# Row statistics from TensorE, lambda powers from Exp and Sin, and an output that is zeroed first

### What does this kernel compute?

```python
xn = layernorm(x)                                   # x: 16384 rows of 1024
# state-space branch, on u = layernorm(xn) * gamma + beta
Lambda = -exp(LR) + 1j * exp(LI)                    # 64 states
C = (CR + 1j * CI) * (exp(Lambda) - 1.0) / Lambda
K = einsum('hn,nl->lh', C, exp(Lambda[:, None] * pos)).real
y = irfft(rfft(u, 2L) * rfft(K, 2L))[:L] + D * u
# expert branch, on xn
scores = xn @ gate_w.T                              # top two of 8, softmax with jitter masks
for e in range(8):
    h = silu(xn @ w1[e].T) * (xn @ w3[e].T)         # 1024 -> 4096
    out += w_tok[:, None] * (h @ w2[e].T)           # 4096 -> 1024
result = x + y + out
```

### What was edited?

1. Row statistics of the own tiles: before, VectorE takes mean and variance of 16 row tiles, loaded for it alone, in units 0 to 30 of expert 0, and those of the 5 gathered tiles ahead of it. After, the gate matrix gets a column of 1/1024 that gives the mean, ScalarE squares the transposed tokens in place, and 32 more float32 matmuls sum the squares. Scale and bias then travel through the token lists, which becomes a second list step ahead of expert 0.
2. The powers 0 to 128 of lambda come from one Exp and two Sin instructions on 129 columns, not from a doubling loop.
3. The output is first filled with zeros from SBUF (16 writes of 512 KB, two after every fourth up unit), not with a copy of x. VectorE adds x to the state-space result (`y_take`), from the row tile that is there for the state-space branch anyway; ScalarE's `y_evac` is gone.
4. Row tiles have 3 buffers instead of 2. The prefix starts at unit 24 (was 56), own tiles start every 21 or 22 units from unit 106 (was every 16 from 144), and the second gather comes after block 5 (was 14).
5. Up unit 0 waits for two transposed tiles, not for five; for expert 0 VectorE takes them from PSUM. The last half of the last expert's down product goes row tile by row tile.

```diff
-G_STAT = 0
-G_PRE = 56
-G_OWN = 144
+NX = 3
+
+
+G_PRE = 24
+
+
+def own_start(j):
+    return 64 * ((j + 5) // 3) + 21 * ((j + 5) % 3)
+
+
+OWN_AT = {own_start(j): j for j in range(NOWN)}
...
+        def row_free(c):
+
+            if NPT <= c < NPT + NOWN:
+                s.wait_ge(S["ye"], c - NPT + 1)
             else:
-                j = c - 16 - NPT
-                src = d_xown[j * T:(j + 1) * T, :]
+                s.wait_ge(S["xn"], c + 1)
+
+        s.wait_ge(S["yz"], 1)
+        for c in range(NPT + NOWN):
+            if c >= NX:
+                row_free(c - NX)
+            if c < NPT:
+                src = d_x[(NFAR + c) * T:(NFAR + c + 1) * T, :]
+            else:
+                src = d_xown[(c - NPT) * T:(c - NPT + 1) * T, :]
             s.dma_start(out=xrow(c), in_=src).then_inc(xr_done(c)[0], 16)
-            if c < 16:
-
-                s.dma_start(out=d_out[c * T:(c + 1) * T, :], in_=d_xown[c * T:(c + 1) * T, :]
-                            ).then_inc(S["base"], 16)
-        s.wait_ge(S["base"], 16 * 16)
+            if c < 8:
+
+                s.wait_ge(S["up"], 4 * c + 2)
+                for k in range(2):
+                    r0 = (2 * c + k) * T
+                    s.dma_start(out=d_out[r0:r0 + T, :], in_=YST[:, :]).then_inc(S["zero"], 16)
+        s.wait_ge(S["zero"], 16 * 16)
...
-            if (e == 0 and i == 14) or (1 <= e <= 6 and i == 1):
+            if (e == 0 and i == 5) or (1 <= e <= 6 and i == 1):
...
+        a.wait_ge(S["pow_v"], 1)
+        a.activation(PMAG[:, 0:129], IOF[:, 0:129], AF.Exp, scale=LAM[:, 8:9]).then_inc(S["pow_a"], 1)
+        a.wait_ge(S["pow_v"], 2)
+        a.activation(PI[:, 0:129], PHA[:, 0:129], AF.Sin)
+        a.activation(PR[:, 0:129], PHB[:, 0:129], AF.Sin).then_inc(S["pow_a"], 1)
+
+        def squares(g):
+            a.wait_ge(S["score"], g + 1)
+            a.activation(XTB[g], XTB[g], AF.Square).then_inc(S["sqr"], 1)
+
+        squares(0)
+        squares(1)
...
+        ts(PHA[:, 0:129], IOF[:, 0:129], LAM[:, 3:4], OP.mult)
+        ts(PHI[:, 0:129], PHA[:, 0:129], 1.0 / TWO_PI, OP.mult, 0.5, OP.add)
+        copy(PHB[:, 0:129], PHI[:, 0:129])
+        fma(PHA[:, 0:129], PHB[:, 0:129], -TWO_PI, PHA[:, 0:129])
+        fma(PHA[:, 0:129], PHB[:, 0:129], TWO_PI_ERR, PHA[:, 0:129])
+        ts(PHB[:, 0:129], PHA[:, 0:129], PI_C, OP.is_gt)
+        fma(PHA[:, 0:129], PHB[:, 0:129], -TWO_PI, PHA[:, 0:129])
+        ts(PHB[:, 0:129], PHA[:, 0:129], -1.0, OP.mult, PI_C, OP.is_gt)
+        fma(PHA[:, 0:129], PHB[:, 0:129], TWO_PI, PHA[:, 0:129])
+        ts(PHA[:, 0:129], PHA[:, 0:129], PI_C, OP.min, -PI_C, OP.max)
+        ts(PR[:, 0:129], PHA[:, 0:129], HALF_PI, OP.is_gt)
+        ts(PHB[:, 0:129], PHA[:, 0:129], HALF_PI, OP.add)
+        fma(PHB[:, 0:129], PR[:, 0:129], -TWO_PI, PHB[:, 0:129])
+        ts(PHB[:, 0:129], PHB[:, 0:129], PI_C, OP.min, -PI_C, OP.max)
+        v.sem_inc(S["pow_v"], 1)
...
+        v.tensor_mul(PI[:, 0:129], PI[:, 0:129], PMAG[:, 0:129])
+        v.tensor_mul(PR[:, 0:129], PR[:, 0:129], PMAG[:, 0:129])
+        v.tensor_copy(NIF[:, 10:11], PMAG[:, 128:129])
...
-        blk = 1
-        while blk < T:
-            lo, hi = slice(0, blk), slice(blk, 2 * blk)
-            v.tensor_scalar(PW[:, 0:blk], PI[:, lo], LAM[:, 15:16], None, OP.mult)
-            v.tensor_scalar(PW[:, 128:128 + blk], PI[:, lo], LAM[:, 14:15], None, OP.mult)
-            v.drain()
-            v.scalar_tensor_tensor(PR[:, hi], PR[:, lo], LAM[:, 14:15], PW[:, 0:blk], OP.mult, OP.subtract)
-            v.scalar_tensor_tensor(PI[:, hi], PR[:, lo], LAM[:, 15:16], PW[:, 128:128 + blk], OP.mult, OP.add)
-            v.drain()
-            square(14, 14)
-            blk *= 2
...
+        v.wait_ge(S["sqsel"], 1)
+        v.tensor_copy(MEAN, sc10[:, :, 8])
+        v.tensor_copy(MSQ[:, 0:12], sc10[:, 0:12, 9])
+        v.tensor_copy(MSQ[:, 12:16], PS[5][:, 160:200].rearrange("p (j e) -> p j e", e=10)[:, :, 9])
+        v.drain()
+        mul(VAR, MEAN, MEAN)
+        tt(VAR, MSQ, VAR, OP.subtract)
+        ts(V1, VAR, 0.0, OP.max, EPS, OP.add)
+        rsqrt(R1, V1, 16)
+        v.scalar_tensor_tensor(NB1, MEAN, -1.0, R1, OP.mult, OP.mult)
+        v.drain()
+        split3([vt3[:, :, 2 + i] for i in range(3)], R1, PA[:, 0:16])
+        split3([vt3[:, :, 5 + i] for i in range(3)], NB1, PA[:, 0:16])
+        list_matrices(0, 8)
...
-        for part, tiles in enumerate(((0, 1, 2), (3, 4))):
-            for t in tiles:
-                n = tile_rows(t)
-                v.wait_ge(S[f"ga{t}"], 16)
-                row_stats(GST[0:n, 2 * t:2 * t + 2], gx(t), n)
...
-            if g < 32 and g % 2 == 0:
-                s = g // 2
-                v.wait_ge(*xr_done(s))
-                row_stats(OMV[:, 2 * s:2 * s + 2], xrow(s))
-                v.sem_inc(S["xst"], 1)
...
+        def y_take(j):
+            v.wait_ge(S["yi"], j + 1)
+            if j:
+                v.wait_ge(S["sadd"], 16 * j)
+            for hh in range(2):
+                sl = slice(512 * hh, 512 * hh + 512)
+                if j < NOWN:
+                    q = v.tensor_add(YST[:, sl], PS[6 + hh][:, :], xrow(NPT + j)[:, sl])
+                else:
+                    q = v.tensor_copy(YST[:, sl], PS[6 + hh][:, :])
+            q.then_inc(S["ax"], 1)
+            v.drain().then_inc(S["ye"], 1)
...
+        def square_sums(g):
+
+            t.wait_ge(S["sqr"], g + 1)
+            ps = PS[g] if g < 3 else PS[4]
+            for c in range(8):
+                k = c % 4
+                q = mm(ps[32 * k:32 * k + 10, :], ONEC, XTB[g][:, 512 * c:512 * c + 512],
+                       g == 3 and c < 4, c >= 4)
+            q.then_inc(S["sqd"], 1)
...
-            if u == 0:
-                t.wait_ge(S["te"], 5 * ve + 5)
+            if u < 2:
+                t.wait_ge(S["te"], 5 * ve + (2 if u == 0 else 5))
...
+        def last_half(ve):
+
+            for q8 in range(4, 8):
+                t.wait_ge(*w_done(24 * ve + 16 + q8))
+            for r in range(5):
+                ps = down_bank(1, r)
+                if r:
+                    t.wait_ge(S["eva"], 8 * ve + r)
+                for f in range(NF):
+                    w = wblk(24 * ve + 20 + f // 8)[:, 512 * (f % 8):512 * (f % 8) + 512]
+                    if r < 4:
+                        q = mm(ps[:, :], ht3[:, f, 128 * r:128 * r + 128], w, f == 0, f == 31)
+                    else:
+                        q = mm(ps[64 * (f % 2):64 * (f % 2) + 64, :], ht3[:, f, 512:576], w, f < 2, f >= 30)
+                q.then_inc(S["dn"], 1)
```

More of the change, by code:

```diff
@@ L152, in build_program @@
     WFI = XROW[:, 780:908]
[L153 to L164, removed]
+    IOF = XROW[:, 908:1040]
+    IOI = XROW[:, 1040:1172].bitcast(I32)
+    ONEF = XROW[:, 1172:1300]
+    GATE = XROW[:, 1300:1364]
+    GATEC = XROW[:, 1364:1444]
+    ONEC = XROW[:, 1444:1454]
+    SELM = XROW[:, 1454:1464]
+    PIX = XROW[:, 1464:1472]
+    PIXI = XROW[:, 1472:1480].bitcast(I32)
+    PTMP = XROW[:, 1480:1500]
+    ANG = XROW[:, 1500:2012]
+    ANI = XROW[:, 2012:2524].bitcast(I32)
+    PHA, PHB = ANG[:, 0:132], ANG[:, 132:264]
+    PHI = ANI[:, 0:132]
+    PMAG = ANG[:, 264:396]
     KF = XH
-    DROW = FOLD
     DROWB = GB
@@ L224, in sync_prog @@
             s.dma_start(out=LAM[rows, 1:2], in_=d_li).then_inc(S["par"], 16)
-        s.wait_ge(S["iota"], 1)
         s.dma_start(out=GATE, in_=d_gate).then_inc(S["gate_ld"], 16)
-        for g in range(4):
-            s.dma_start(out=XTB[g], in_=d_xt[g]).then_inc(S[f"xt{g}"], 16)
[L229 to L235, removed]
+        s.dma_start(out=XTB[0], in_=d_xt[0]).then_inc(S["xt0"], 16)
+        for half in range(2):
+            rows = slice(64 * half, 64 * half + 64)
+            cols = slice(512 * half, 512 * half + 512)
+            s.dma_start(out=SRE[rows, :], in_=d_cr[:, cols]).then_inc(S["cc_ld"], 16)
+            s.dma_start(out=SIM[rows, :], in_=d_ci[:, cols]).then_inc(S["cc_ld"], 16)
+        s.dma_start(out=DROWB[0:1, :], in_=d_D).then_inc(S["cc_ld"], 16)
+        for g in range(1, 4):
+            s.dma_start(out=XTB[g], in_=d_xt[g]).then_inc(S[f"xt{g}"], 16)
         s.dma_start(out=HP[:, :], in_=d_hp).then_inc(S["hp_ld"], 16)
@@ L438, in xhat @@
         def xhat(m, scale, bias):
-            a.wait_ge(*xr_done(16 + m))
+            a.wait_ge(*xr_done(m))
             if m:
                 a.wait_ge(S["u"], m)
[L443 to L458, removed]
+            a.activation(XH[:, :], xrow(m), AF.Identity, bias=bias, scale=scale).then_inc(S["xn"], 1)
+        for t in range(2):
             norm_gathered(0, t)
-            if t:
-                take_transposed(0, t - 1)
-        take_transposed(0, 4)
+        a.wait_ge(S["earg"], 1)
+        a.activation(EX12, EX12, AF.Exp).then_inc(S["exq"], 1)
+        for t in range(2, 5):
+            norm_gathered(0, t)
         for e in range(E):
@@ L563, in row_stats @@
             v.drain()
+        v.wait_ge(S["iota"], 1)
+        v.tensor_copy(IOF, IOI)
```

(183 more changed lines are left out.)

396 lines of the change are left out of this document (153 added, 243 removed).

### Where does the old version spend its time?

One profiled execution on the slowest core, in us unless ns is written; L12 is line 12 of the kernel. 1 busy time (PEld: TensorE's weight loads), 2 busy tenths in 40 slices (PEclk: granted clock), 3 DMA queues, 4 the chain that ended last, 5 costly groups with the idle time before them and its releaser, 6 DMA issues.

```text
span 1794.0 us, 28086 instructions; the slowest of 8 cores (1774.1 to 1794.0 us)
## 1 busy us (share of the span) xinstructions
PE 1555.7 (87%) x11665; PEld 1085.0 (60%) x11674; DVE 738.7 (41%) x1663; ACT 388.2 (22%) x727; POOL 286.6 (16%) x337
## 2 busy tenths in 40 slices
PE   2535568999999969997999599996999999999994
PEld 0323457568855856475754578465874778468842
DVE  6531337238823645155722477234751522012200
ACT  0020112312331212122231122311231222212200
POOL 0000000141003200230002301041102300130003
PEclk7657789999999989998999899998999999999997
DMA  7099996999999998899999989899987999899854
GB/s 223 20 197 201 185 201 131 194 155 210 191 179 163 195 178 162 143 170 178 165 155 146 181 151 172 151 153 188 167 151 135 169 181 172 132 163 163 144 90 55
DMA packets 54184, 289.77 MB, mean 162 GB/s; under 512 B 6945, under 2 KB 6945, under 8 KB 28706
## 3 DMA queue, kind: packets, MB, share of 16 engines
q0 software_dynamic: 45696, 247.48, 82.3%
q1 hardware_dynamic: 8354, 40.41, 7.9%
HBM read 461.94 MB, written 35.65 MB: 277 GB/s over the span
## 4 chain that ended last, share of the span: by engine, by line
PE 73%; DMA 11%; issue 7%; DVE 4%; POOL 2%; DVEq 2%; ACT 0%; PEldq 0%; ACTq 0%; PEld 0%; POOLq 0%
PE PSF L1125 72%; DMA XROW<-x_shift 6%; DMA RING<-w_blocks 2%; POOL out L322 1%; DMA GX<-x_shift,IDX 1%; PE PSF L1206 1%; DMA out<-XH 1%; DMA out<-STG,IDX 1%; POOL GX L304 0%; DVE HT L880 0%; DVEq L809 0%; DVEq L561 0%; DVE BST L559 0%; DVE LAM L524 0%; PEldq L1176 0%
## 5 line engine op out<-in xcount | busy, mean ns | idle before, releaser
L1125 PE MATMUL PSF<-XETA,RING 128*128 128x256 bf16 (+1 forms) x4096 | 475.6, 280 | 62.4 <-DVE HT L880 57.9
L1125 PE MATMUL PSF<-RING,HT 128*128 128x512 bf16 (+1 forms) x2560 | 514.7, 380 | 0.0
L1125 PEld LDWEIGHTS PSF<-XETA,RING 128*128 128x128 bf16 x4096 | 407.4, 101 | 135.4 <-DVE HT L880 36.8
L1125 PE MATMUL PSF<-XETB,RING 128*128 128x256 bf16 (+1 forms) x4096 | 462.5, 275 | 1.0 <-issue 0.5
L1125 PEld LDWEIGHTS PSF<-XETB,RING 128*128 128x128 bf16 x4096 | 399.3, 98 | 70.2 <-issue 10.2
L880 DVE TENSOR_TENSOR HT<-SIL,PSF 128x256 bf16<-128x256 bf16 (+1 forms) x512 | 230.3, 454 | 414.8 <-ACT SIL L428 398.7
L1125 PEld LDWEIGHTS PSF<-RING,HT 128*128 128x128 bf16 (+1 forms) x2560 | 220.4, 100 | 273.6 <-issue 33.3
L428 ACT ACTIVATE SIL<-PSF 128x256 bf16<-128x256 f32 (+1 forms) x512 | 208.5, 411 | 768.7 <-PE PSF L1125 767.9
L286 POOL DMA_DIRECT2D RING<-w_blocks x192 | 112.7, 591 | 1358.0 <-PE PSF L1125 1315.4
L543 DVE COPY FOLD<-PSF 64x512 f32<-64x512 f32 x16 | 11.1, 693 | 350.4 <-PE PSF L1125 342.6
L322 POOL DMA_INDIRECT out<-STG,IDX x80 | 127.4, 1593 | 64.4 <-issue 40.3
(11 more groups left out here) (249 smaller groups left out, 757.8 us busy)
## 6 DMA issues: line engine op xcount, KB each, us to landing
RING<-w_blocks POOLq DMA_DIRECT2D x192, 1024.0 KB, 13.8
XROW<-x_shift SPq DMA_DIRECT2D x42, 512.0 KB, 13.4
out<-x_shift SPq DMA_DIRECT2D x16, 512.0 KB, 18.3
out<-XH POOLq DMA_DIRECT2D x16, 512.0 KB, 12.4
HT<-x_ownT SPq DMA_DIRECT2D x2, 2048.0 KB, 13.2
GX<-x_ownT SPq DMA_DIRECT2D x1, 2048.0 KB, 20.5
RING<-x_ownT SPq DMA_DIRECT2D x1, 2048.0 KB, 27.6
out<-STG,IDX POOLq DMA_INDIRECT x80, 11.0
```

Of the source, the lines that this page charges most:

```text
L1125: return t.matmul(o, l, r, start=first, stop=last, skip_group_check=True)
```

### How long did it take before?

| what | value |
|---|---|
| time, median of 3 runs | 1804.21 us (1798.3 to 1859.82) |
| the profiled execution's own time | 1795.8 us |
| its span on the slowest core (core 7) | 1794.0 us |
| spans of all cores | 1774.1 to 1794.0 us |
| granted TensorE clock, mean of a core | 0.930 to 0.943 of full speed |
| busy on core 7: TensorE, VectorE, ScalarE, GpSimd | 87%, 41%, 22%, 16% of the span |
| DMA packets of core 7 | 289.77 MB, 162 GB/s on average |
| of it, weight blocks | 192 of 1024 KB |
| row tiles `XROW<-x_shift` | 42 of 512 KB, median 13.4 us from issue to landing |
| copies of x into the output `out<-x_shift` | 16 of 512 KB, median 18.3 us |
| doubling loop of the lambda powers on VectorE | from 21.6 to 36.7 us |
| first up matmul of expert 0 | 123.7 us |
| first transposes for expert 1, between the first down blocks of expert 0 | 327.4 us |

### What happened to the run time?

The kernel now needs 8.0% less time.

The changed kernel took 1654.87 us (median; 1642.62 us in the profiled execution) against 1804.21 us before. The ratio is 0.9198, with a 95% interval of 0.9165 to 0.9231. It compares fast executions alone, as in some executions of either kernel the cores of a die show a lower granted clock (0.858 to 0.864 in one of the changed kernel, 1820.53 us).

The account below looks back on a forecast made before the run. It took the start to wait for VectorE and the gather, and expert 0 to be bound by bytes. 58 us there plus 6 at the end, with a little for copies, made 68: 1804 to 1736 us, range 1704 to 1772.

Parts of the forecast that it names:

- Experts 1 to 7 hardly move: Experts 1 to 7: same weights, row tiles and TensorE work, so time hardly moves and 64.7 us of stalls stay.
- Expert 0 is bounded by bytes: Up units of expert 0: dropping 16 row loads, 8.4 MB at 182 GB/s, saves 46 us.
- A little for fewer reads by the copies: Filling the output: it no longer reads x, which saves a little, about 4 us.
- The first up matmul comes 15 to 20 us sooner: Ahead of expert 0: gather issued some 12 us sooner, nothing measured on gathered tiles, first up matmul 15 to 20 us sooner.
- The end: Last scatters, 1772 to 1781 us after a 14.4 us wait: spreading them under the last down product saves some 6 us.
- The prediction's case for a small gain: Weight stream returns the gain as stalls in experts 1 to 7; about 25 us remain, 1780 us; within 2%: 0.11.

Follow-up runs that it names:

- the first run: Changed kernel with 16 unread row loads put into units 0 to 30 of expert 0, fourth prefix row behind the sixteenth load: ratio 0.9447, 1686.27 us.
- the second: Changed kernel with the same 16 unread row loads, fourth and fifth prefix rows asked for between them: ratio 0.9455, 1699.85 us.

### Why was the prediction right in direction and half the size?

The kernel took 1654.87 us, below the forecast range of 1704 to 1772 us. The main cause of the miss, shown by runs, lies in experts 1 to 7: the state-space result got a buffer of its own and the own tiles more room, so ScalarE no longer stands, in the middle of its fixed order of work, behind the landing of one DMA. With both put back the changed kernel lost 63 of its 145 us. Of the 153 us between the two profiled executions 69 lie in the up units of experts 1 to 7, and 64 in those of expert 0, where 16 row loads with their waits and 16 reads of x are gone; how the 64 us divide among these is shown only in part.

**"Experts 1 to 7 hardly move; their stalls stay, as the weights still come late." Wrong, and the largest miss.** The profile before showed TensorE waiting 64.7 us between 400 and 1600 us, eight times, released by "issue". The prediction read this as late weight blocks, though the same trace has TensorE wait 2.6 us for one. It was the tile `XH`: the state-space result was staged in it, the add into the output read it by DMA, and ScalarE had to see that add land before it could write the next normalised row there. ScalarE's `SIL` instructions, which every product and so every up unit needs, stood behind that wait in order. ScalarE's own list of waits, in the trace of the kernel before, says so: 71.1 us in 7 waits, up to 20.3 us each, for `DMA out<-XH`. The change gave the staging a tile of its own and put the own tiles 21 units apart. With only the shared tile put back the changed kernel lost 45 us, with only the old start and 16-unit spacing put back 27 us, and with both 63 us; with both, TensorE's "issue" waits were back at 68.0 us. The weights were not what was waited for: the blocks took longer to land after the change (median 22.9 us instead of 13.8, of the 96 of 192 whose landing the profile tells), and the stalls were gone all the same. The adds, too, landed later than before (median 24.3 us instead of 12.4), but VectorE waited only 9.9 us for them in all.

**What a stall costs beyond its length, not in the forecast.** TensorE comes out of a stall at a lower clock. From 675 to 679 us of the kernel before, behind the wait of 16.85 us, the granted clock was 0.56 of full speed, near the lower of its two levels (1.2 of 2.4 GHz); the first two 128x512 matmuls there took 0.59 and 0.63 us, against 0.38 us ahead of the wait. Over the up units of experts 1 to 7 the granted clock rose from 0.96 to 1.00 with the change, and of the 69 us about 50 are idle time of TensorE and 19 the shorter time that it was busy. In expert 0 it rose from 0.86 to 0.97, and about 14 of the 64 us are busy time.

**"Expert 0 is bounded by bytes: 16 row loads, 8.4 MB at 182 GB/s, are 46 us." Too small, and only part of the mechanism.** The up units of expert 0 took 63.8 us less, with the copies of x gone as well. With the 16 loads and their statistics alone put back, the changed kernel lost 68 us and these up units took 214.5 us instead of 129.9, 84.6 us more. At the 214 GB/s of the changed kernel's own up units 8.4 MB would be 39 us (an estimate). The rest fits products that stand behind one row each: VectorE waited 74.0 us for rows in that run, with two buffers and landings of up to 31 us, TensorE 62.8 us for VectorE, and the DMA share was 0.86 instead of 1.02. The kernel before has the same two waits in expert 0, 81.9 us of VectorE for rows and 54.5 us of TensorE for products; its DMA share was 0.98 up to product 30 (128 to 249 us) and 0.78 behind it. With the loads alone and no reader, the changed kernel lost 45 us in one run and 46 us in the other. That is not the price of the bytes either: in these runs SyncE's queue stood behind the landings of the unread rows, so one prefix row came late in the first run and two in the second, and TensorE stood 45 and 43 us behind them. Product 30 came 79 to 80 us after product 0 there, against 69 us in the changed kernel and 148 us with the reader, but only 7 of the 16 rows had been asked for by then. So bytes at the stage's rate do not account for the whole of the 68 us, and how much of it they are stays open. The Trainium skill, in "DMA: Bandwidth & Descriptors", section "Issuing engines are not separate DMA queues", says that transfers started by different engines run on the same 16 DMA engines and interleave. The traces agree: with 16 copies of x put back on SyncE's queue, TensorE waited 26.5 us for weight blocks of GpSimd's queue.

**"A little for fewer reads by the copies": mis-sized.** The prediction gave about 4 us to writing zeros instead of copying x. With the copies put back the kernel lost 25 us. The 100 us from 150 us on show why: the DMA share is 1.01 in one and 1.02 in the other, but 193 GB/s are moved instead of 216, GpSimd issued 9 weight blocks instead of 14, and TensorE waited 26.5 us for weights. Why a copy holds the DMA engines longer than a write of zeros from SBUF was not tested.

**"The first up matmul comes 15 to 20 us sooner." Half of what it was.** It came 31 us sooner. The forecast put the gather 12 us sooner; it was issued at 66.2 us instead of 84.8, as the tables' matmuls started at 21.7 us instead of 45.7. Behind the gather, 39.0 us before (84.8 to 123.7) became 26.5 us (66.2 to 92.7), since the statistics of the gathered tiles were ready without the gathered rows. The second list step is not free: the five gathered tiles landed from 75.2 to 84.2 us, but ScalarE took the first of them at 84.5 us, once the list was ready. The statistics, the fewer transposed tiles that unit 0 waits for and VectorE's help with them were not told apart by a run.

**Given back, not forecast: 16.7 us in the first down product.** Expert 0 now ends its up units at 226.7 us with the queues still full, and the scatters of its first half land late. Core by core it is 8 to 16 us. ScalarE's first evacuation of the second half waited 33.9 us for one of them (its timeline in the changed kernel), and TensorE 11.1 us for ScalarE:

```profile
301.43 0.69 ACT L456 ACTIVATE STG<-PSF,LW 128x512 f32<-128x512 f32 x1 [33.92 <-DMA out<-STG,IDX]
```

**The end: right.** The prediction spread the last scatters under the last down product. Forecast 6 us, measured 7.6 us. The wait of 14.4 us ahead of the last scatters is gone from the chain, and one scatter follows the last matmul.

The parts do not add up: 63 us for the buffer and the spacing, 68 us for the rows, 25 us for the copies and 31 us for the start make 187 us against 145 us of measured gain. The rows and the copies stood in the same stage, and what expert 0 wins the down product behind it gives back in part. The prediction's case for a small gain has a slip of its own: its two terms, 46 us for the bytes and 6 us for the end, are 52 us and not 25, and would give 1752 us, not 1780. Nothing was run that puts back the start alone; its 31 us are read from the two traces.

### What carries over to other kernels?

When the engine that sets the time waits for "issue", ask who waits for what on the engines that feed it, in order: a wait that stands in front of a feeding instruction costs the same as one of its own. A buffer that a DMA reads should not be the one that an in-order engine must write next, above all where the DMA queues are full: with a second buffer and a longer period, landings twice as slow left TensorE 18.4 us of waits from 400 to 1600 us where there had been 71. And a stage with nearly full DMA queues can still be bound by the order of waits: compare the product of bytes and rate with a run that moves the bytes with no reader, and see to it that this run asks for the bytes at the same units. Here it asked for 7 of 16 rows in the stretch that was compared, and so left the question open.

### What did the runs show of the hardware?

At nearly the same share the DMA engines moved very different amounts: 154 GB/s at 0.97 in the kernel before from 700 to 800 us (a down product and the first up units behind it), 249 GB/s at 0.98 with the unread rows in expert 0 (165 to 240 us). Part of that is how bytes are counted, as a weight block counts with the 1024 KB that are written, though twice as much float32 is read (the page of the kernel before has 461.94 MB read from memory and 289.77 MB of packets). But 216 against 193 GB/s, with writes of zeros or copies beside the same stream, shows that a full share is no measure of the rate. And latency under a full queue is long and uneven: in the up units of expert 0 of the changed kernel three 512 KB row tiles took 28.6, 49.1 and 54.2 us from issue to landing, against a median of 14.4 us of the 8 tiles whose landing the profile tells.
